# New per-engine orders for the same pieces of a four-layer attention kernel

**Profiler page.** How to read it: one execution, slowest core, us unless ns; L and a number is a source line. 1 busy time by engine, 2 the same in 40 slices (tenths; PEclk the granted TensorE clock), 3 DMA queues, 4 the chain that set the end, 5 groups by cost and what they waited for, 6 DMA issues and landing times.

```text
span 383.0 us, 6658 instructions; the slowest of 8 cores (379.8 to 383.0 us)
## 1 busy us (share of the span) xinstructions
PE 331.4 (87%) x2472; PEld 230.0 (60%) x2472; DVE 244.8 (64%) x552; ACT 178.4 (47%) x504; POOL 134.3 (35%) x136
## 2 busy tenths in 40 slices
PE   0999999998869999999768998468988798999993
PEld 0865565554435556775534787246666676778872
DVE  2347687784632654497975569986759956762544
ACT  1155665756255755763424323027145622733623
POOL 3123646534414264364932304470016602300000
PEclk9999999999986999999997899966999999999998
DMA  7999640000000000000000000000000000000001
GB/s 153 314 323 327 129 92 2 1 3 3 27 0 2 1 2 0 2 1 1 2 0 2 0 2 1 2 0 0 2 0 3 1 4 0 2 2 0 0 2 55
DMA packets 8145, 13.96 MB, mean 36 GB/s; under 512 B 3505, under 2 KB 7217, under 8 KB 7474
## 3 DMA queue, kind: packets, MB, share of 16 engines
q1 hardware_dynamic: 8114, 13.55, 12.4%
HBM read 13.02 MB, written 0.52 MB: 35 GB/s over the span
## 4 chain that ended last, share of the span: by engine, by line
PE 64%; DVE 21%; ACT 5%; issue 4%; POOL 3%; DMA 2%; SPq 0%; DVEq 0%; ACTq 0%; POOLq 0%
PE bank L583 8%; PE bank L602 7%; PE bank L691 7%; PE bank L618 7%; PE bank L707 6%; DVE av L1681 4%; PE bank L984 4%; PE bank L1009 4%; PE bank L555 2%; DVE nm L1514 2%; PE bank L567 2%; PE bank L673 2%; DMA fold_w<-in_wts_dram 2%; PE bank L957 2%; PE bank L719 2%
## 5 line engine op out<-in xcount | busy, mean ns | idle before, releaser
L1354 POOL TENSOR_TENSOR p<-p,rs 128x512 f32<-128x512 f32 x64 | 66.2, 1054 | 83.3 <-DVE rs L1521 83.3
L1114 ACT ACTIVATE p<-bank,nm 128x256 f32<-128x256 f32 x128 | 59.2, 474 | 48.4 <-DVE nm L1514 45.8
L1514 DVE TENSOR_REDUCE nm<-bank 128x2 f32<-128x512 f32 x64 | 42.1, 683 | 29.2 <-PE bank L583 29.1
L602 PE MATMUL bank<-wts,p 128*128 128x128 f32 x256 | 41.1, 287 | 9.6 <-POOL p L1354 4.8
L602 PEld LDWEIGHTS bank<-wts,p 128*128 128x128 f32 x256 | 28.1, 143 | 30.8 <-issue 15.6
L583 PE MATMUL bank<-c_d,q 64*128 64x256 f32 x256 | 38.1, 419 | 1.4 <-ACT p L1114 1.2
L618 PE MATMUL bank<-pt,v 128*64 128x256 f32 x256 | 36.2, 406 | 1.4 <-ACT pt L1128 0.8
L1371 POOL TENSOR_TENSOR rstd<-ve,nhalf 128x2 f32<-128x2 f32 x10 | 7.0, 703 | 75.2 <-DVE ve L1598 75.1
L583 PEld LDWEIGHTS bank<-c_d,q 64*128 64x128 f32 x256 | 24.1, 197 | 10.2 <-issue 7.8
L1528 DVE COPY pt<-bank 128x512 f32<-128x512 f32 x32 | 21.6, 684 | 11.1 <-PE bank L602 9.1
L1681 DVE TENSOR_TENSOR_SCAN av<-wsh,av 128x256 f32<-128x256 f32 x32 | 28.0, 915 | 0.0
(11 more groups left out here) (205 smaller groups left out, 616.4 us busy)
## 6 DMA issues: line engine op xcount, KB each, us to landing
wts<-in_wts_dram SPq DMA_DIRECT2D x4, 1856.0 KB, 20.7
x_d<-in_x_dram SPq DMA_DIRECT2D x4, 256.0 KB, 4.7
c_d<-in_ctx_dram SPq DMA_DIRECT2D x4, 256.0 KB, 6.8
wts<-in_wts_dram SPq DMA_DIRECT2D x1, 1024.0 KB, 12.1
fold_w<-in_wts_dram SPq DMA_DIRECT2D x2, 384.0 KB, 8.5
x_t<-in_x_dram SPq DMA_DIRECT2D x4, 128.0 KB, 6.0
sx<-in_ctx_dram SPq DMA_DIRECT2D x4, 128.0 KB, 13.3
out_dram<-xh SPq DMA_DIRECT2D x4, 128.0 KB, 1.8
```

Source lines behind the costliest of these rows:

```text
L602: last = tr(turn_bank(g, h)[:, kt * C + qt * P:kt * C + (qt + 1) * P], p0[:, h % 4, qt, kt * P:(kt + 1) * P], ident)
L1114: last = A(p0[:, h % 4, qt, :], ring(g, bank)[:, qt * C:(qt + 1) * C], ACT.Exp, bias=nm0[:, h % 4, qt:qt + 1], accum_out=rs0[:, h, qt:qt + 1])
L1354: GT(p0[:, h % 4], p0[:, h % 4], rs0[:, h].unsqueeze(2).to_broadcast([P, 2, C]), ALU.mult).then_inc(on(g, "l0_P"), 1)
L1514: V.tensor_reduce(nm0[:, h % 4, :], two(ring(g, RING_USE[g]["scores", n, h // 2] + h % 2)[:]), AX, ALU.max, negate=True).then_inc(on(g, "l ...
```

**Timings so far.**

| | before |
|---|---|
| time, median of 3 runs | 385.55 us (385.05 to 402.33) |
| profiled execution: its own time | 384.82 us |
| profiled execution: span of the slowest core | 383.0 us (cores: 379.8 to 383.0) |
| TensorE matmul busy | 331.4 us, 87%, 2472 instructions |
| VectorE busy | 244.8 us, 64%, 552 instructions |
| ScalarE busy | 178.4 us, 47%, 504 instructions |
| GpSimd busy | 134.3 us, 35%, 136 instructions |
| chain that ended last | TensorE 64%, VectorE 21%, ScalarE 5%, issue 4%, GpSimd 3%, DMA 2% |

**Task.**

```python
# layer 0: cross attention over channels as positions, 8 heads of 64
q = einsum('oc,ncs->nos', Wq, norm(x)) + bq;  k, v = split(einsum('od,nds->nos', Wkv, ctx) + bkv)
y = einsum('nhqk,nhkc->nhqc', softmax(q k^T), v);  x = x + Wo y + bo
# layer 1: RWKV block: token shift, five mixes, then per head the recurrence over 64 tokens
a = k_l[..., :, None] * v_l[..., None, :]
out = einsum('bhs,bhst->bht', r_l, faaaa * a + s);  s = a + w_l[..., None] * s
# ... group norm, gate, Wo; then a feed-forward with sigmoid(xr @ fWr) * (relu(xk @ fWk)**2 @ fWv)
# layer 2: self attention, cross attention (16 heads of 16), gelu MLP of 1024
# layer 3: x + alpha * (softmax(q k^T / 16) v) w_o, keys and values from the context
```

**Patch.** The five strings of letters are replaced. Each string holds as many of each letter as before, so each engine does the same pieces, and within one kind of work in the same sequence; only how the kinds are interleaved differs. The pieces, their waits, tiles and buffers stay.

```diff
@@ -164,23 +164,23 @@
 
 TURNS = dict(
     scalar=(
-        "fqfeeeweeeqteeeeeetweeqtyeeeeetewyeeqeeteeeewteyeteqeeeteetyweetqteeteeteetwtyeetMMqMtteeMeettMeeytweeMMtqMMeeMtetetteetwyeetteett"
-        "tyNNNMMNMNNNMNNMMNMMMMMNNMNMMMMMMNMNNMMNNNMMMMNNMMNNNNNNMNNMMNNMMNMMMMMNNNNNNMMNMNNNMNMNNMNNNNNNNMNMNMNN"
+        "fqfeeeeeweqeteeeteeweyeqteeeeeetewyeqeteeeeteweeyqeeteeteetyweeqtteeteeteettwyeetMMMqteeMteetteyeMwtMeeMqMeMetMetettetetweyeteettt"
+        "tyNMNNMNMNNMNNMNMNMMMMMNNNMMMMMMMMNNMNMNNNMMMMMMNMNNNNNNNNNMMNNMMMNMMMMMNNMNMNMNMNNNMNNNNNNNNNNNMNNMNMNN"
     ),
     vector=(
-        "nnnnfqmmfmrfmwrmmttfqmrtmtmmrmttrmwtrmmtqrtmmtrnmmtmrntmnwtrmmtrtqmmxmrtmtrmmtrwmtnmtmrtmqttrmmtmrmtrwxMMMmmtMrqmmmrmmmrwrtmmtrqMM"
-        "mmrmmMMmrMMmrMxwmtmtrqmmMmrMmMMrMMMmMmMrMwtMMmmtMrMmmMrMMMMMMMxNNNMNNMNMNMNMNNMMMMNNNNMMNNMNNNNNNNNNMNNNNNNNMMMMNMNMMNNMMNNMMNNNMM"
-        "MNMNNMMMMMMMMMNNNNNNNMNNNMNNMMNNMNNMNMNNNNNMNNNNNMMNNMNMNMNMNMNMMNNMNNNNMNNMNNMNMNMNN"
+        "nnnnfqmfmrmmwfmrtmqtrmtmmmrfttmrtwmrtmtmrqtmtmmtmrmrtmnmmwnrrqttmxtmmmrtrntmmtnmmwtrrmtmtqtrmmttrmmrtxwmmMtMrqMmmmrmmrmrwMtmmtrqmM"
+        "MmrmmrMMMMmmMwmmrrtqtxmmMMMMMrmMmMMrmMmMrMwMmtmMrMtMmmMMMrMMMMxNNNMMNNNMNMNNNMMMMMNMMNNNMNNNNNNNNNNMNNNNMNNNNMMMNNMMNMNMMNNMMNNNMM"
+        "MMNNMNMMMMMMMMNNMNNNNNMNNNNNMNMNMNNMMNNNNNNMNNMMMNMMNMNMNNMNNNMMNMNNNNNNNNNMNNMNNMMNN"
     ),
     gpsimd=(
-        "npppppppppppppppppnpppppppppppppppppMpMpppppppppppppMMpMppMpppMpppMpMppMppMMppMNMMNNNNNNMMNNNNNNNNMMMMNMNMMMMNNNNNMNNNNN"
+        "npppppppppppppppppppppppppnppppppppppMppppMppppppppppMpMMMMppppppMpMppMpMpMpppNMMMNNNNNNMMNNNNNNNMNMMMNMNMMMMNNNNNMNNNNN"
     ),
     tensor=(
-        "nfnfsfssfsftststtsvstvtstvtststvsttsvtvtssvttnvsvntssvtttstsvsttvtsvsttstvtvstvtsvvttsvtstvMMstMtMsvtstvststvstvtstvvtsvtstMvsMtMs"
-        "tMvtMvstMsMvtstMtsMvsMtMMtsMMttvvtsMtvsvMtstMMtMvvttvMvNNMNMNMNNMNMNNNMNNMMNMNNNMNMNNMNNNNMNNNMMMNMMNMMMMMNMNNNMMNMNMNMMNNNMMMMNNN"
-        "NNNNMMNNMMNNMNMNMNNNNNNNNMNNMMNMNMNNMNNMNNMNNNMMNN"
+        "nfnfsfssfssttfstststtvvtssttvvststvvsttstvvsttststnvsvsttnstvtvtstvssttvsstvtvtstvttsvvtstvtsMvMststtsvMtsvtstvtvstvtMsvsttMsMtvts"
+        "MMvtMsvMstMstMstvMMMstMvtMstvMtMttssvMvMtMstvMttvtvtMvvMNNNMMNNMNNMNNNMNMMMNNNNMNMNNNMNNNNMNNNMMMNMMNMMMMMNMNNMMNMNNMNMMNMMNNMNMNM"
+        "MNNNNNNNMMNNMNMNMMNNNMNNNNNMNNMMNMNNNNMNNNMNNNMMNN"
     ),
-    sync="xMMMNNN",
+    sync="xNMMMNN",
 )
```

**Estimate beforehand.** TensorE, busy 331 of 383 us, was taken to bound the kernel; about a fifth of 11.3 + 5.1 + 8.5 = 24.9 us of idle time, some 5 us, would come back, giving 380.5 us, between 371 and 389.

**After the run.** The edit cost 3.1% of the run time.

The new orders take 403.65 us (median of 6 runs, 396.63 to 405.86), against 385.53 us before. The ratio to the kernel before is 1.0307, 95% interval [1.0286, 1.0328]: slower by 3.1%, about 12 us.

A forecast was written before the change was run, and what follows sets the result against it.

The forecast's parts named there:

- A fifth of the 24.9 us of idle time comes back: TensorE idle time, 11.3 us in layer 0's attention plus 5.1 and 8.5 us later: about a fifth, some 5 us, returns.
- the two stretches behind it: 200 us region: 180 to 200 and 240 to 260 us, TensorE idle 5.1 and 8.5 us while VectorE is nearly full.
- The letters move by a few places only, so little changes: In each engine's string, letters move a few places; first-group pieces enter attention about as before, and both strings end alike.
- The strongest way to the other side is a piece with a late input ahead of a ready one: In an engine's fixed order, such a piece adds a second 8.5 us stall like that of 240 to 260 us: about 394 us.
- The clock as something to win, at most 5.2 us: First layer's attention, 20 to 180 us: one 40 us stretch below full clock could return at most 5.2 us more.
- The stretch that it named: One of four 40 us stretches between 20 and 180 us, granted 0.87 of full clock against 1.00 in the others.

**Why the prediction was wrong.**

It forecast 380.5 us; the new orders are 3.1% slower, about 397 us. The main cause is TensorE's clock. The new orders alternate short turns of transposes and small value products of both groups' attention in layer 2, near 305 us, and behind them most cores run at 1.2 GHz for up to 17 us, where the old orders kept 2.4 GHz. With that place alone put back the ratio to the kernel before falls from 1.0307 to 1.0108, and the slowest core from 395.2 to 387.2 us: 8 of the 12 us. The second cause is a plain delay: group 1's last feed-forward product, moved behind two pieces of group 0. Changed alone in the old orders it makes the kernel 0.9% slower [0.6%, 1.2%]. The new order of layer 0 alone costs 0.4% [0.2%, 0.5%].

On the slowest core the parts do not simply add up. With the feed-forward product alone put back the kernel stays 3.1% slower, while the median over all cores falls from 391.8 to 383.3 us. Four of the eight profiled cores of that kernel had one stretch of 17.1 us, behind the attention, and took 387.3 to 389.4 us; the slowest, 393.6 us, had a second one at 199 us, of a cause not found. In each of the four executions one or two cores took 393.5 us or more. The three cores without any ran the same new attention order in 381.6 to 383.4 us, where the cores of the kernel before took 379.8 to 383.0 us. So it is the clock that costs the time behind the attention, and not waits of the new order there.

Step by step:

- *A fifth of the 24.9 us of idle time comes back.* This failed. On the core that did best the same stretches hold 24.0 us where they held 24.8; on the others it is up to 27.4 us. In layer 0 the idle time rose on every core, from between 10.9 and 11.5 us to between 12.9 and 14.7 us; in the two stretches behind it the best core gained 2.2 us, and at 267 us it was 0.9 us ahead. That was all it won.
- *The letters move by a few places only, so little changes.* This failed, and it is the step to learn from. A move of one letter by two places on TensorE carried group 1's product from ahead of group 0's transposes to behind its query product. VectorE waited 3.87 us for it where it had waited 0.60 (4.98 us on a core whose clock was at half just before), and TensorE 2.29 us for the norm that follows. How far a letter moves says nothing here; whose input waits for it does.
- *The strongest way to the other side is a piece with a late input ahead of a ready one: a stall of 8.5 us, 394 us.* The mechanism was named rightly, but slower had a chance of only 0.14, and the size was off: the fixed order set group 1 back by 3.3 us at that place, and 3.0 us reached the end when it was the only change. That the forecast's 394 us lies near the measured 397 us is luck: most of the loss came from the clock.
- *The clock as something to win, at most 5.2 us.* The stretch that it named did improve, from a granted clock of 0.87 to 0.96 before to 0.96 to 1.00, but no time came of it: with the new order of layer 0 alone the clock rose from 0.961 to 0.970 in the median of the cores, and the median core took 381.7 us, as before (381.9). What failed is that a loss was put at nothing. A new order can make slow stretches as well as end them: on core 7 of the kernel after, TensorE was at 1.2 GHz for 20.5 us longer than on core 6 of the same execution, and took 11.1 us longer.

In no place between 260 and 370 us did TensorE of core 7 idle for more than 2.3 us at once, and yet the clock fell twice. The Trainium skill, "TensorE: Matmul & The Clock Gate", section "A second HAM failure mode: psum-queue depth-cycling", describes a kernel in which frequent short idle times between groups of matmuls make the clock swing between its two levels; the trace agrees in that no long gap was needed. That the turns of small matmuls matter and not the gap of 1.2 to 1.6 us ahead of them is shown in part: with that gap filled by repeated matmuls the clock still fell on seven of eight profiled cores (395.2 us), and with the 16 transposes repeated as well it held behind the attention on seven of eight. The ratio was then 1.0203 [1.0113, 1.0293] against 1.0307 [1.0286, 1.0328], with 3.4 us more work, and the median core 4.6 us faster.

Left open: which of the moved transposes and products does it, what makes one core escape and its neighbour not, and which change brought the slow stretch of 17 us at 199 us, seen on one core of the kernel after and on one core of the kernel with the feed-forward product put back. None of these was tried by itself. Nor was the attention place changed alone in the old orders, so whether it lowers the clock there too is not shown.

**What to carry to other kernels.**

When an order changes, follow each moved piece to the engine that waits for its output, and price that wait; the number of places it moved and the busy shares did not tell it here. Look at the granted clock as something that an order can lose: in this kernel a stretch of small matmuls in short turns lost it. On eight cores the slowest one sets the time: with the feed-forward product put back, 5 of 32 cores took over 393 us, and that was enough to set the time in all four executions. Compare cores within one execution before comparing kernels: equal programs with different spans pointed to the clock here, and a delay that all of them shared pointed to the order.

**What the runs showed of the hardware.**

- A core can stay at 1.2 GHz while TensorE is nearly always busy: with the feed-forward product put back, core 1 was busy for 9.35 of the 10 us from 316 us on, at clock 0.50 throughout.
- The same instructions at the same pace went both ways: in that execution cores 1 and 3 ran the attention place alike (the last value products took 2.06 us on both), and only core 1's clock fell behind it, for 17.1 us; their spans were 388.0 and 383.1 us.
- Repeating work that had been done went with a faster median core: 3.4 us of added matmuls, and the median core 4.6 us quicker (387.2 against 391.8 us).
- A higher mean clock did not make a faster core: with the new order of layer 0 alone the median clock was 0.970 against 0.961, and the median span 381.7 against 381.9 us.
